# A graph network kernel: W1 folded into the message weights, the first layer's message copy moved from VectorE to ScalarE

## The chip, the cores and the metric

The kernel runs on one core of one Trainium2 chip. The metric is the device time of one execution in microseconds; the runs of one kernel are summed up by their median. Five engines run their own instruction lists and meet at semaphores: TensorE (PE in the profile; PEld is its weight load), VectorE (DVE), ScalarE (ACT), GpSimd (POOL) and SyncE (SP), which here only issues DMAs.

## The reference

A graph of N = 12,500 nodes with 64 features and 400,000 edges; three layers of message passing with an MLP before and after the sum over edges.

```python
h = jnp.maximum(_layernorm(x, axis=-1), 0.0)
for l in range(L):                       # L = 3
    def mlp(z):
        return jnp.maximum(z @ W1[l] + b1[l], 0.0) @ W2[l] + b2[l]
    msgs = mlp(h[col])
    agg = jax.ops.segment_sum(msgs, row, num_segments=N)
    h = mlp(h + agg)
return x + (h @ Wf + bf)
```

The message of a node does not depend on the edge, so `agg` is C · mlp(h), where C is the 12,500 × 12,500 matrix that counts the edges between two nodes.

## The kernel before

**Stages.** (1) Until about 50 us the edges are packed, the windows of edges found, x is normalised. (2) The **build**, about 51 to 899 us: C is made as a dense matrix of 4-bit counts and stored in DRAM, in 196 steps, k = 0 to 195 (`for k in range(BUILD * HG)`, written out once for each engine). From k = 32 on, the build also multiplies the first layer's messages with the finished part of C. (3) The **tail** of layer 1, about 899 to 1008 us. (4) Layers 2 and 3, about 1008 to 2092 us: for each, 7 stretches of 1,792 destination nodes; a stretch runs over 14 chunks of 7 tiles of source nodes (`multiply_stretch`). In the code layers are l = 0, 1, 2.

**A step of the build.** VectorE compares keys with iotas (`make_hots`, L772: first the narrow table of words, then the wide one of rows) and transposes the counts of step k-2 (`turn_counts`, L780). GpSimd multiplies the narrow table by weights (`weigh`, L649). TensorE multiplies the two (`multiply_group`, L1399, 32 products in two halves). ScalarE copies each half out of PSUM (`keep_batch`, L1205, two per step, then the small L1208). VectorE's transpose of step k waits for these copies, and `make_hots` of step k+2 for the products of step k.

**Beside it, in steps 0 to 27, the first layer's messages**, 13 blocks m of 512 nodes each (the last has 128). In an even step ScalarE normalises (`make_h0`, L1145, 8 instructions, up to step 18; two in step 20) and copies the transposed block (`keep_h0`, L1179); TensorE transposes (L1384) and makes the message of the block before (`make_message`, L1418). In an odd step TensorE makes the hidden values (L1410) and ScalarE adds b1 and takes the ReLU (L1275, L1276). VectorE, at the end of odd step k = 2m+3, adds b2 to message m while it copies it out of PSUM (`keep_message`, L799) and takes its peak (L803). Each engine works through its list in order. The peak over all blocks fixes the scale with which messages are split into two fp16 parts (`parts`).

**An MLP between sums and messages.** The sums over C of a stretch lie in two PSUM banks. VectorE scales them into `zP` (`read_sums`, L909 in layer 1, L912 after). TensorE multiplies by W1 (step "u" of `mlp_stage`, L1519, 4 products of 64×64 by 448 columns), VectorE adds the node's own hidden value `hT` (`add_own`, L923), ScalarE takes the ReLU (`epilogue`, L1298), TensorE makes the next layer's own values ("own", L1527, with the fused W2·W1) and the next messages ("m0", "m1", L1547). TensorE does these between chunks of the next stretch, so the products with C (L1435) cover the other engines. At the end of layer 3 nothing follows, and the steps come one after the other.

**Weights.** At k = 38 and 39 (`FUSE_AT`) TensorE turns W2 (`turn_weights`), ScalarE copies it (`copy_weights`, L1220), TensorE multiplies it with the next W1 (`multiply_weights`).

Of the kernel before, what the change touches and what calls it, by code (L numbers as in the profile page):

```python
# [9 lines left out]
ACT = mybir.ActivationFunctionType  # L10
AX = mybir.AxisListType
ds = bass.ds

P = 128
# [105 lines left out]
def gnn_kernel(nc, x, src, dst, W1, b1, W2, b2, Wf, bf, out):  # L120
    ctx = ExitStack()
    with ctx:
# [30 lines left out]
        b2row = sb("b2row", [P, L, D], F32)  # L153
        bfrow = sb("bfrow", [P, D], F32)
# [82 lines left out]
        assert at <= ARENA  # L237
        win_words = win.rearrange("p t c -> p (t c)")
# [23 lines left out]
        def kept_sums(st, b):  # L262
# [37 lines left out]
            "counts_unpacked", "chunks_multiplied", "counts_used", "sums_kept", "sums_done", "sums_read", "u_done", "u_added", "u_kept", "own_done", "own_kept", "v_kept",  # L300
            "weights_turned", "weights_copied", "weights_multiplied", "weights_fused", "m_done", "m_kept", "x_again", "out_done", "out_made", "out_read", "out_stored",
# [93 lines left out]
        def exchanged(u, b):  # L395

            return b * min(u // SB, ROUNDS - 2) % 2
# [287 lines left out]
        def _(dve):  # L685
# [109 lines left out]
            def keep_message(m):  # L795
                n = min(MB, HALF_T - m * MB)
                dve.wait_ge(s["message0_done"], m + 1)
                to = halves[:, m * MB:m * MB + n, :, :]
                v.tensor_tensor(to, ps[:, 2, 0:n * P].rearrange("p (k w d) -> p k w d", w=2, d=D),  # L799
                                b2row[:, 0:1, :].unsqueeze(1).to_broadcast([P, n, 2, D]), ALU.add).then_inc(  # L800
                    s["message_kept"], 1)
                dve.wait_ge(s["message_kept"], m + 1)
                v.tensor_reduce(peak[:, m:m + 1], to, AX.XYZ, ALU.max, apply_absolute_value=True).then_inc(  # L803
                    s["peak_found"], 1)
# [95 lines left out]
            def read_sums(l, i):  # L900

                g = i + l * SB
                for b in range(SBB):
# [7 lines left out]
                    else:  # L911
                        v.tensor_scalar(zP[:, cols], ps[:, b, 0:NB], scal[:, l, 6:7], None, ALU.mult).then_inc(  # L912
                            s["sums_read"], 1)

            def add_own(l, i, b):

                g = i + l * SB
                if l:
                    dve.wait_ge(s["own_kept"], 2 * l * SB)
                else:  # L920
                    dve.wait_ge(s["hidden0_kept"], BLOCKS)
                dve.wait_ge(s["u_done"], g * 2 + b + 1)
                v.tensor_tensor(U[:, b * NB:(b + 1) * NB], ps[:, 4 + b, 0:NB], hT[:, ds(i * SBH + b * NB, NB)],  # L923
                                ALU.add).then_inc(s["u_added"], 1)

            def finish(l, i, w):
# [4 lines left out]
                if l < L - 1:  # L931
                    dve.wait_ge(s["m_done"], g * 2 + 2)
                    to = halves[:, ds(i * 7 + first, n), :, :]
                    v.tensor_tensor(to, bank, b2row[:, l + 1:l + 2, :].unsqueeze(1).to_broadcast([P, n, 2, D]),  # L934
# [16 lines left out]
            def stretch(l, i, before, last=False):  # L951

                read_sums(*before)
                first = before[0] < l
                if l == 1 and first:
                    unpack(i, l, 1, 0)
                    finish(0, SB - 2, 0)
                    finish(0, SB - 2, 1)
                    lower_parts(1, 4)
                for c in range(1, CH):  # L960
                    if not (l == 1 and first and c == 1):
                        unpack(i, l, c, 0)
                    if c in (2, 3):
                        add_own(*before, c - 2)
# [25 lines left out]
            for k in range(BUILD * HG):  # L990
# [12 lines left out]
                if k >= 3 and k % 2 == 1 and k // 2 - 1 < BLOCKS:  # L1003
                    keep_message(k // 2 - 1)
# [9 lines left out]
                if k == FUSE_AT + 2:  # L1014
                    dve.wait_ge(s["weights_fused"], 1)
# [8 lines left out]
            for i in range(SB):  # L1024
                n = ROUND * (UNITS - SB + i)
                if i:
                    read_sums(0, i - 1)
                    add_own(0, i - 1, 0)
                    add_own(0, i - 1, 1)
# [20 lines left out]
            add_own(L - 1, SB - 1, 0)  # L1050
            add_own(L - 1, SB - 1, 1)
# [53 lines left out]
        def _(act):  # L1105
# [35 lines left out]

            def make_h0(m):
# [66 lines left out]

            def keep_sums(u, b):  # L1210
# [6 lines left out]

            def copy_weights():
                act.wait_ge(s["weights_turned"], 1)
                a.copy(uS[:, 0:3 * P], ps[:, 2, 0:3 * P])  # L1220
# [442 lines left out]
```

## Time and profile before

| | us |
|---|---|
| median of 3 runs | 2105.37 |
| lowest, highest | 2104.68, 2106.91 |
| profiled execution, its own time | 2106.24 |
| its span in the trace | 2104.5 |
| PE busy | 1956.5 (93%) |
| DVE busy | 1402.2 (67%) |
| ACT busy | 869.3 (41%) |
| POOL busy | 551.6 (26%) |

The profiled execution took 1.74 us more than its span. The shares are means over stages with different limits: VectorE is busy nine tenths and more of each slice up to 899 us and about four tenths after, TensorE the other way round. The chain of waits says which engine each stretch hangs on; the timeline gives starts, so that the distance from one start to the next is what an instruction costs its engine (durations overlap by about 0.1 us).

### The profile page before, as it was taken

The page shows a single profiled execution, that of the slowest core. Times are in us where ns is not written, and L with a number is a line of the kernel's source. Part 1 is how long each engine was busy: PE and PEld are TensorE (multiplying, and loading weights), DVE is VectorE, ACT ScalarE, POOL GpSimd, SP SyncE. Part 2 cuts the span into 40 slices and gives each one's busy share as a digit, 9 for nine tenths or more (in the row PEclk, how much of TensorE's full clock was granted, in tenths as well). Part 3 has the DMA queues.
Part 4 walks back from the last instruction along what each step waited for, and adds up shares of the span by engine and source line. Part 5 has one row for each costly group of instructions (what it writes and reads, how often), then busy time and mean ns, then how long its engine had stood idle before and what let it go on. Part 6 is the DMA issues. An engine that isn't in the chain of part 4 may idle for free.

```text
span 2104.5 us, 57794 instructions
## 1 busy us (share of the span) xinstructions
PE 1956.5 (93%) x24911; PEld 1195.1 (57%) x24911; DVE 1402.2 (67%) x1613; ACT 869.3 (41%) x2278; POOL 551.6 (26%) x270
## 2 busy tenths in 40 slices
PE   4566889999999999999999999999999999999998
PEld 3454555555555555555555555555555556555554
DVE  8999999999999999945543343433465434334333
ACT  5986999999999999922200000000010000000000
POOL 2666666666666665600000000000000000000000
PEclk9886999999999999999999999999999999999999
DMA  7356667767776767762553554554554555555452
GB/s 208 87 135 193 187 166 224 202 196 209 202 210 194 204 164 222 193 178 78 170 149 113 171 153 116 177 146 125 162 153 142 166 164 158 156 163 163 141 170 73
DMA packets 332933, 346.21 MB, mean 165 GB/s; under 512 B 21562, under 2 KB 303992, under 8 KB 332184
## 3 DMA queue, kind: packets, MB, share of 16 engines
q1 hardware_dynamic: 327516, 335.59, 55.7%
q0 software_dynamic: 2352, 6.43, 1.1%
q8 instruction: 198, 3.24, 0.7%
q10 hardware_dynamic: 2816, 0.53, 0.2%
q14 instruction: 51, 0.42, 0.1%
HBM read 252.58 MB, written 89.89 MB: 163 GB/s over the span
## 4 chain that ended last, share of the span: by engine, by line
PE 59%; DVE 29%; issue 6%; DMA 2%; ACT 2%; POOL 1%; SPq 0%; DVEq 0%; POOLq 0%; ACTq 0%
PE ps L1435 55%; DVE arena L772 15%; DVE arena L780 7%; DVE arena L814 2%; DVE arena L819 2%; POOL arena L649 1%; PE ps L1547 1%; PE ps L1399 1%; PE ps L1519 1%; DMA arena<-in_src_dram 1%; DMA arena<-counts_dram 1%; DVE arena L749 1%; PE ps L1527 1%; DMA counts_dram<-arena 1%; ACT arena L1205 0%
## 5 line engine op out<-in xcount | busy, mean ns | idle before, releaser
L1435 PE MATMUL ps<-arena,parts 128*64 128x448 fp8e4 x16464 | 1608.2, 354 | 4.0 <-DVE parts L860 2.1
L1435 PEld LDWEIGHTS ps<-arena,parts 128*64 128x64 f16 x16464 | 915.7, 110 | 653.7 <-issue 50.3
L896 DVE TENSOR_SCALAR arena<-arena 128x3136 uint16<-128x3136 uint16 x196 | 191.3, 976 | 576.2 <-PE ps L1435 576.2
L649 POOL TENSOR_TENSOR arena<-arena,weight_now 128x416 int32<-128x416 int32 x196 | 480.3, 2451 | 301.2 <-DVE arena L772 299.7
L1298 ACT ACTIVATE arena<-arena 128x448 f32<-128x448 f32 x42 | 23.9, 577 | 976.7 <-DVE arena L923 976.7
L772 DVE TENSOR_TENSOR arena<-row_iota,key_now 128x3584 f16<-128x3584 f16 (+1 forms) x196 | 403.9, 2061 | 0.0
L1205 ACT ACTIVATE arena<-ps 128x800 uint16<-128x800 f32 x392 | 345.8, 894 | 41.7 <-PE ps L1399 41.0
L1399 PE MATMUL ps<-arena 128*128 128x53 fp8e4 x6272 | 204.4, 189 | 93.8 <-POOL arena L649 79.5
L1399 PEld LDWEIGHTS ps<-arena 128*128 128x128 f16 x6272 | 186.8, 98 | 167.1 <-issue 100.8
L1190 ACT ACTIVATE few_far<-row_iota,few_now 128x128 f16<-128x128 f16 x656 | 216.4, 445 | 0.0
L780 DVE STREAM_TRANSPOSE arena<-arena 128x800 int32<-128x800 int32 x196 | 196.7, 1004 | 0.3 <-ACT row_edges L1208 0.3
L897 DVE TENSOR_SCALAR arena<-arena 128x3136 uint16<-128x3136 uint16 x196 | 190.2, 970 | 0.0
L640 POOL PARTITION_ALL_REDUCE scal<-scal x2 | 2.0, 1014 | 629.6 <-DVE scal L839 629.6
L662 POOL PARTITION_ALL_REDUCE good<-good x1 | 0.4, 409 | 557.4 <-DVE good L1048 557.4
L772 DVE TENSOR_TENSOR arena<-word_iota,key_now 128x832 uint16<-128x832 f16 x196 | 114.0, 582 | 0.0
L1196 ACT ACTIVATE arena<-few_far 128x512 f16<-128x512 f16 x164 | 105.3, 642 | 0.0
L814 DVE TENSOR_SCALAR arena<-arena 128x3136 uint16<-128x3136 uint16 x82 | 78.2, 953 | 5.9 <-DMA arena<-counts_dram 5.0
L819 DVE TENSOR_SCALAR arena<-arena 128x3136 uint16<-128x3136 uint16 x82 | 76.6, 934 | 0.0
L1249 ACT ACTIVATE parts<-msg,scal 128x448 f16<-128x448 f32 x42 | 26.0, 672 | 98.8 <-DVE msg L934 55.6
L634 POOL DMA_INDIRECT arena<-edges_dram,start_i x49 | 63.6, 1297 | 8.1 <-issue 6.3
L1215 ACT ACTIVATE msg<-ps 128x448 f32<-128x448 f32 x70 | 40.0, 571 | 28.0 <-PE ps L1435 28.0
L912 DVE TENSOR_SCALAR arena<-ps,scal 128x448 f32<-128x448 f32 x28 | 19.1, 684 | 42.7 <-PE ps L1435 42.6
(145 smaller groups left out, 851.0 us busy)
## 6 DMA issues: line engine op xcount, KB each, us to landing
arena<-counts_dram SPq DMA_DIRECT2D x294, 784.0 KB, 4.8
counts_dram<-arena SPq DMA_DIRECT2D x784, 100.0 KB, 2.1
h_dram<-parts SPq DMA_DIRECT2D x2, 1536.0 KB, 7.2
edges_dram<-arena SPq DMA_DIRECT2D x2, 1400.0 KB
arena<-in_x_dram SPq DMA_DIRECT2D x14, 192.0 KB
out_dram<-arena SPq DMA_DIRECT2D x14, 192.0 KB
arena<-in_dst_dram SPq DMA_DIRECT2D x1, 1400.0 KB
arena<-in_src_dram SPq DMA_DIRECT2D x1, 1400.0 KB
```

The source lines that it names most:

```text
L649: nc.gpsimd.tensor_tensor(pairs, pairs, weight_now[:, h * HW:(h + 1) * HW].unsqueeze(2).to_broadcast([P, HW, WORDS // 2]), ALU.mult).then_ ...
L772: return v.tensor_tensor(out, numbers.rearrange("p (m two) -> p m two", two=2).unsqueeze(1).to_broadcast(shape), key.unsqueeze(2).to_broad ...
L780: v.transpose(ctile[:, k % TURNED, :].bitcast(I32), stage[:, k % 2, :].bitcast(I32)).then_inc(s["counts_turned"], 1)
L814: v.tensor_scalar(spread[:, n % WIDE, 0, :].bitcast(U16), ring0[:, n % RING0, :].bitcast(U16), 0x0F0F, None, ALU.bitwise_and)
L819: v.tensor_scalar(spread[:, n % WIDE, 1, :].bitcast(U16), ring0[:, n % RING0, :].bitcast(U16), 4, 0x0F0F, ALU.logical_shift_right, ALU.bit ...
L896: v.tensor_scalar(spread[:, c % WIDE, 0, :].bitcast(U16), packed, 0x0F0F, None, ALU.bitwise_and)
L897: v.tensor_scalar(spread[:, c % WIDE, 1, :].bitcast(U16), packed, 4, 0x0F0F, ALU.logical_shift_right, ALU.bitwise_and).then_inc(s["counts_ ...
L1190: last = a.activation(few_far[:, c, :], row_iota[:], ACT.Abs, bias=few_now[:, k % HG, c:c + 1])
L1196: a.activation(hot_r[:, k % SLOTS, 0:FEW, :], few_far[:], ACT.Relu, scale=-RK_UNIT, bias=1.0).then_inc(s["few_made"], 1)
L1205: a.activation(to, product(q)[:, :, 0:2 * LP].rearrange("p c (m two) -> p c m two", two=2), ACT.Copy, scale=1.0 / WEIGHT_UNIT)
L1399: last = t.matmul(product(q)[:, c, 0:COLS], hot_r[:, slot, w, :], hot_c8[:, slot, w, 0:COLS], start=True, stop=True)
L1435: last = t.matmul(ps[half(c), b, 0:NB], parts[:, tile, half(part)], spread[:, wide, c ^ exchange, at:at + NB].bitcast(F8), start=start and ...
```

## The change

The message weights of layer l become W2·W1 and their bias b2·W1, so that the sums over C come out already multiplied by W1. `turn_weights` and `copy_weights` move from k = 38 to the place ahead of the first key transpose, and two new steps follow them there, `make_message_weights` (TensorE) and `keep_message_weights` (ScalarE). The "u" step goes. In layers 2 and 3 `read_sums` scales the sums and adds `hT` in one instruction, and `add_own` is left in layer 1 alone, without a wait on TensorE. In steps 3 to 27 of the build TensorE adds the bias of the first layer's message as a product with a row of ones, ScalarE copies the message (`keep_message`), between its two `keep_batch`, and VectorE takes the peak (`peak_of_message`).

```diff
-            def keep_message(m):
+            def peak_of_message(m):
                 n = min(MB, HALF_T - m * MB)
-                dve.wait_ge(s["message0_done"], m + 1)
-                to = halves[:, m * MB:m * MB + n, :, :]
-                v.tensor_tensor(to, ps[:, 2, 0:n * P].rearrange("p (k w d) -> p k w d", w=2, d=D),
-                                b2row[:, 0:1, :].unsqueeze(1).to_broadcast([P, n, 2, D]), ALU.add).then_inc(
-                    s["message_kept"], 1)
                 dve.wait_ge(s["message_kept"], m + 1)
-                v.tensor_reduce(peak[:, m:m + 1], to, AX.XYZ, ALU.max, apply_absolute_value=True).then_inc(
-                    s["peak_found"], 1)
+                v.tensor_reduce(peak[:, m:m + 1], halves[:, m * MB:m * MB + n, :, :], AX.XYZ, ALU.max,
+                                apply_absolute_value=True).then_inc(s["peak_found"], 1)
...
-                        v.tensor_scalar(zP[:, cols], ps[:, b, 0:NB], scal[:, l, 6:7], None, ALU.mult).then_inc(
-                            s["sums_read"], 1)
...
+                        dve.wait_ge(s["own_kept"], 2 * l * SB)
+                        dve.wait_ge(s["own_done"], 2 * g if l < L - 1 else 2 * l * SB)
+                        if l == L - 1:
+                            dve.wait_ge(s["m_done"], 2 * g)
+                        v.scalar_tensor_tensor(U[:, cols], ps[:, b, 0:NB], scal[:, l, 6:7], hT[:, ds(i * SBH + b * NB, NB)],
+                                               ALU.mult, ALU.add).then_inc(s["sums_read"], 1)
+
+            def add_own(i, b):
+
+                dve.wait_ge(s["hidden0_kept"], BLOCKS)
+                dve.wait_ge(s["sums_read"], i * 2 + b + 1)
...
+            def copy_weights():
+                act.wait_ge(s["weights_loaded"], 16 * WEIGHT_LOADS)
+                for l in range(L):
+                    a.activation(b2_wide[:, l, :], ones[0:D, :], ACT.Copy, scale=b2s[0:D, l:l + 1])
+                act.wait_ge(s["weights_turned"], 1)
+                a.copy(turned, ps[:, 2, 0:L * P]).then_inc(s["weights_copied"], 1)
+
+            def keep_message_weights():
+                act.wait_ge(s["message_weights_made"], 1)
+                a.copy(W2b[:], ps[:, 2, 0:L * P].rearrange("p (l c) -> p l c", l=L))
+                a.copy(message_bias[:], ps[:, 1, 0:L * D].rearrange("p (l d) -> p l d", l=L)).then_inc(s["weights_fused"], 1)
...
+            def keep_message(m):
+                n = min(MB, HALF_T - m * MB)
+                act.wait_ge(s["message0_done"], m + 1)
+                a.copy(halves[:, m * MB:m * MB + n, :, :],
+                       ps[:, 2, 0:n * P].rearrange("p (k w d) -> p k w d", w=2, d=D)).then_inc(s["message_kept"], 1)
...
                 keep_batch(2 * k)
+                if k >= 3 and k % 2 == 1 and k // 2 - 1 < BLOCKS:
+                    keep_message(k // 2 - 1)
                 if FEW_FROM <= k + 1 < BUILD * HG:
                     make_few_rows(k + 1)
                 keep_batch(2 * k + 1)
...
+            def make_message_weights():
+
+                pe.wait_ge(s["weights_copied"], 1)
+                for l in range(L):
+                    t.matmul(ps[:, 2, l * P:(l + 1) * P], turned[:, l * P:(l + 1) * P], W1b[:, l, :], start=True, stop=True)
+                    last = t.matmul(ps[:, 1, l * D:(l + 1) * D], b2_wide[:, l, :], W1s[0:D, l, :], start=True, stop=True)
+                last.then_inc(s["message_weights_made"], 1)
...
             def make_message(m):
-                pe.wait_ge(s["hidden0_kept"], m + 1)
+                if m == 0:
+                    pe.wait_ge(s["weights_fused"], 1)
                 if m:
                     pe.wait_ge(s["message_kept"], m)
...
+                t.matmul(ps[:, 2, 0:n * P].rearrange("p (k d) -> p k d", d=D), ones[0:1, :],
+                         message_bias[0:1, 0:1, :].to_broadcast([1, 2 * n, D]), start=True, stop=False)
+                pe.wait_ge(s["hidden0_kept"], m + 1)
...
-                if kind == "u":
-
-                    wait_alone(pe, s["sums_read"], (g + 1) * SBB)
-                    for b in range(SBB):
-                        for r in range(2):
-                            last = t.matmul(ps[half(r ^ b), 4 + b, 0:NB], W1s[half(r), l, :], zP[half(r), b * NB:(b + 1) * NB],
-                                            start=True, stop=True)
-                        last.then_inc(s["u_done"], 1)
-                elif kind == "o":
+                if kind == "o":
```

ScalarE in steps 2 and 3 of the build: from the normalising of block 4 (L1145) to the first hidden value of block 1 (L1275). Before:

```order
L1145 ACTIVATE parts<-msg,stat 128x64 x8
L1179 COPY hT<-ps 128x512
L1205 ACTIVATE arena<-ps 128x16x25x2 x2
L1208 ACTIVATE row_edges<-ps 128x32
L1275 ACTIVATE hT<-ps,b1s 128x512
```

The same place in the changed kernel (L1162, L1196, L1222, L1225, L1294 are the same lines; L1230 is `keep_message`):

```order
L1162 ACTIVATE parts<-msg,stat 128x64 x8
L1196 COPY hT<-ps 128x512
L1222 ACTIVATE arena<-ps 128x16x25x2
L1230 COPY msg<-ps 128x512
L1222 ACTIVATE arena<-ps 128x16x25x2
L1225 ACTIVATE row_edges<-ps 128x32
L1294 ACTIVATE hT<-ps,b1s 128x512
```

The copy of message 0 stands between the two halves of step 3's counts, behind the normalising and the copy of step 2.

TensorE in the tail, from one stretch's sums to the next message products. Before ("u" is L1519, "own" L1527, "m0" and "m1" L1547):

```order
L1435 MATMUL ps<-arena,parts 64x448 x28
L1519 MATMUL ps<-arena,W1s 64x448 x4
L1435 MATMUL ps<-arena,parts 64x448 x28
L1527 MATMUL ps<-arena,W1b 64x448 x4
L1435 MATMUL ps<-arena,parts 64x448 x28
L1547 MATMUL ps<-W2b,arena 64x64 x14
L1435 MATMUL ps<-arena,parts 64x448 x28
L1547 MATMUL ps<-W2b,arena 64x64 x14
```

After (L1473 are the products with C, L1549 is "own", L1569 "m0" and "m1"):

```order
L1473 MATMUL ps<-arena,parts 64x448 x280
L1549 MATMUL ps<-arena,W1b 64x448 x4
L1473 MATMUL ps<-arena,parts 64x448 x28
L1569 MATMUL ps<-W2b,arena 64x64 x14
L1473 MATMUL ps<-arena,parts 64x448 x28
L1569 MATMUL ps<-W2b,arena 64x64 x14
```

The four products of "u" are gone and two runs of products with C have become one.

TensorE ahead of the build's first group, in the changed kernel: from the search for the windows' starts (L1377) to the first key transposes (L1388, L1390), which followed each other directly before:

```order
L1377 MATMUL ps<-row_edges,parts 128x201 x49
L1396 MATMUL ps<-ident,W2b 128x128 x3
L1403 MATMUL ps<-W1b,arena 128x128
L1404 MATMUL ps<-W1s,arena 128x64
L1403 MATMUL ps<-W1b,arena 128x128
L1404 MATMUL ps<-W1s,arena 128x64
L1403 MATMUL ps<-W1b,arena 128x128
L1404 MATMUL ps<-W1s,arena 128x64
L1388 MATMUL ps<-ident,rk_now 128x128
L1390 MATMUL ps<-ident,keys_row 128x128 x2
L1432 MATMUL ps<-arena 128x53 x32
```

The turning of W2 (L1396), which stood at k = 38, and six products that are new (L1403 W2·W1, L1404 b2·W1) now stand ahead of the first key transposes.

## Rows read from the trace of the kernel before

**Rows 1.** Stretches: us; busy us (instructions) of PE, PEld, DVE, ACT, POOL; clock, DMA, GB/s.

```profile
66.00:172.00 106.00, 64.57 (x971) 51.73 (x969) 102.54 (x98) 93.30 (x236) 70.91 (x30) 0.85 0.53 132
300.00:600.00 300.00, 282.70 (x4430) 175.28 (x4428) 297.76 (x283) 277.29 (x744) 189.13 (x88) 1.00 0.72 202
1008.00:1560.00 552.00, 551.61 (x6056) 324.02 (x6056) 236.80 (x293) 34.90 (x62) 0.35 (x1) 1.00 0.50 146
```

**Rows 2.** Timeline, VectorE, 86 to 95 us: start, duration, engine, line, operation, [idle before].

```profile
86.39 0.58 DVE L772 TENSOR_TENSOR arena<-word_iota,key_now 128x832 uint16<-128x832 f16 x1
...
90.02 0.55 DVE L772 TENSOR_TENSOR arena<-word_iota,key_now 128x832 uint16<-128x832 f16 x1
...
94.30 0.69 DVE L803 TENSOR_REDUCE peak<-msg 128x1 f32<-128x512 f32 x1
94.90 0.58 DVE L772 TENSOR_TENSOR arena<-word_iota,key_now 128x832 uint16<-128x832 f16 x1
```

**Rows 3.** Timeline, ScalarE, 91 to 100 us.

```profile
92.53 2.89 ACT L1145 ACTIVATE parts<-msg,stat 128x64 f32<-128x64 f32 x8
...
95.64 1.77 ACT L1205 ACTIVATE arena<-ps 128x800 uint16<-128x800 f32 x2
97.14 0.35 ACT L1208 ACTIVATE row_edges<-ps 128x32 f16<-128x32 f32 x1
...
99.31 0.89 ACT L1205 ACTIVATE arena<-ps 128x800 uint16<-128x800 f32 x1 [0.23 <-PE ps L1399]
```

**Rows 4.** Timeline, GpSimd and TensorE, 95 to 99 us.

```profile
95.63 2.82 POOL L649 TENSOR_TENSOR arena<-arena,weight_now 128x416 int32<-128x416 int32 x1 [2.10 <-DVE arena L772]
98.55 0.63 PE L1399 MATMUL ps<-arena 128*128 128x53 fp8e4 x18 [1.24 <-POOL arena L649]
```

**Rows 5.** Timeline, the first message, ScalarE and VectorE, 66 to 72 us.

```profile
68.03 0.69 DVE L799 TENSOR_TENSOR msg<-ps,b2row 128x512 f32<-128x512 f32 x1 [2.28 <-PE ps L1418]
...
70.94 1.67 ACT L1205 ACTIVATE arena<-ps 128x800 uint16<-128x800 f32 x2
```

**Rows 6.** Timeline, TensorE at the lower clock, 103 to 112 us.

```profile
104.30 2.02 PE L1410 MATMUL ps<-hT,W1b 128*128 128x512 f32 x2 [1.16 <-ACT hT L1179]
107.06 1.60 PE L1399 MATMUL ps<-arena 128*128 128x53 fp8e4 x32 [0.74 <-POOL arena L649]
...
109.37 1.92 PE L1418 MATMUL ps<-W2b,uS 128*128 128x128 f32 x8
```

**Rows 7.** Timeline, before the first histogram, 45 to 50 us.

```profile
45.42 0.48 ACT L1153 COPY keys_row<-arena 128x256 f16<-128x256 f16 x1
...
49.52 0.77 DVE L760 RECIPROCAL stat<-stat 128x98 f32<-128x98 f32 x1 [0.57 <-issue]
```

**Rows 8.** Groups by line: the copy of the turned W2.

```profile
L1220 ACT COPY uS<-ps 128x384 f32<-128x384 f32 x1 | 0.5, 502 | 0.0
```

**Rows 9.** Chain in order of time: one unbroken run in neighbouring stretches, layers 2 and 3.

```profile
1433.88 47.79 PE ps L1435 x504
...
1511.57 47.79 PE ps L1435 x504
...
1972.51 47.79 PE ps L1435 x504
...
2049.16 42.51 PE ps L1435 x448
```

**Rows 10.** Timeline, TensorE between layer 1 and layer 2.

```profile
1008.39 7.17 PE L1435 MATMUL ps<-arena,parts 128*64 128x448 fp8e4 x56 [1.95 <-DVE arena L909]
```

**Rows 11.** Timeline, the end of the last stretch.

```profile
2091.70 0.68 DVE L912 TENSOR_SCALAR arena<-ps,scal 128x448 f32<-128x448 f32 x1 [1.97 <-PE ps L1435]
...
2094.18 1.11 ACT L1298 ACTIVATE arena<-arena 128x448 f32<-128x448 f32 x2 [64.43 <-DVE arena L923]
...
2095.34 0.68 PE L1547 MATMUL ps<-Wfb,arena 64*64 64x64 f32 x28 [1.92 <-ACT arena L1298]
```

**Rows 12.** Timeline, VectorE where the weights were fused.

```profile
231.19 0.98 DVE L814 TENSOR_SCALAR arena<-arena 128x3136 uint16<-128x3136 uint16 x1 [0.85 <-PE ps L1435]
```

## What I expect of the change

> **What bounds the kernel now.** I read the page's chain that ended last first: it runs over VectorE through the build (51 to 899 us) and over TensorE from there on. Then the busy time by stretch [rows 1]: in the middle of the build VectorE works 297.76 of 300 us, in layer 2 TensorE 551.61 of 552 us. Neither has idle time that could take up a delay, so whatever moves VectorE in the build, or TensorE after it, moves the end by as much. The one stretch that needs a closer look is 66 to 172 us, the message phase: VectorE is busy 102.54 of 106 us, and ScalarE, which gets more work there, is already busy 93.30. I therefore took the timeline of one pair of steps apart, engine by engine [rows 2 to 4], then the first message, the start, and the places where TensorE waits late in the kernel.
>
> **The message phase.** Before, a pair of steps costs VectorE 94.90 − 86.39 = 8.51 us [rows 2], with no wait in it. VectorE takes message m in odd step k, and TensorE has made it in step k−1. So nothing of step k itself is waited for.
>
> The change takes the copy off VectorE. Its price there is that of the row of the first message, 0.69 us [rows 5]. But the peak now waits for ScalarE, and ScalarE copies message m behind the first half of step k's counts, which need step k's own histogram product, and behind all that ScalarE has queued from step k−1. Queued behind VectorE's wait are the tables of step k+1, and for those wait GpSimd, TensorE and ScalarE. That closes a loop. From the end of one copy (T) to the end of the next, by distances from start to start:
>
> - the peak until VectorE's next table: 0.60 [rows 2];
> - that table's start until GpSimd starts: 95.63 − 94.90 = 0.73; GpSimd 2.82; TensorE starts 0.10 later, 98.55 [rows 2, 4];
> - TensorE's start until ScalarE takes the first half: 99.31 − 98.55 = 0.76 [rows 3, 4];
> - two halves and the small copy: 97.14 − 95.64 = 1.50, and 0.07 (an estimate, to the next start) [rows 3];
> - eight normalisings and the copy of hT: 95.64 − 92.53 = 3.11 [rows 3];
> - first half of the odd step: 0.75, half of 1.50 [rows 3]; the new copy of 512 columns: 0.65, taken between the 0.69 that VectorE needs for it [rows 5] and the 0.50 of ScalarE's copy of 384 columns [rows 8], with a tenth for the semaphore.
>
> The sum is 11.09 us against 8.51, so 2.6 more a pair. ScalarE's other work of the odd step runs beside the first three items and costs nothing. There are 8 such intervals (even steps 4 to 18). In the other 4 (steps 20 to 26) the normalisings are short or gone, and another way round is longest: peak 0.60, both tables and the transpose of an even step 90.02 − 86.39 = 3.63 [rows 2], then for the odd step's product and first half 0.73 + 2.82 + 0.10 + 0.76 + 0.75, and the copy 0.65: 10.04 us, 1.5 more. To these comes the first message. Before, its copy ended at 68.03 + 0.69 = 68.72; now ScalarE starts that step's first half at 70.94 [rows 5], and the copy ends at 70.94 + 0.75 + 0.65 = 72.34: 3.6 more. Sum: 3.6 + 8 × 2.6 + 4 × 1.5 = 30.4, less 0.3 for the last message, a quarter as wide, and less about 1.0 for waits on TensorE that the measured phase already holds. That is **29 us** if TensorE runs at full clock.
>
> TensorE's new product for the bias (one row by 512 columns, f32) I price as the f32 product of 512 columns. At full clock it hides, since TensorE is done before ScalarE comes. But the mean granted clock in this phase is 0.85 [rows 1], so three tenths of the time are at 1.2 GHz, and there that product takes 2.02 us and a message 1.92 [rows 6]. The way through TensorE then is: 4.25 to the start of the even group, 109.37 − 107.06 = 2.31 to the message, 2.02, 1.92, then 0.76 + 0.75 + 0.65 = 12.7 us a pair. Over all 12 pairs that would be 8 × 1.6 + 4 × 2.7 = 24 on top; three tenths of it are 7, and in 8 pairs about 1 us is free before it bites, so I take 4. The phase costs **33 us**, between 29 and 53. A gain is no end of this range: it would need ScalarE's copy to be ready when VectorE has done its transpose, which the rows exclude.
>
> The Trainium skill says in Perfetto Trace Analysis, Optimizing Scalar/DVE Operations, that where VectorE is saturated, handing some of its work to ScalarE may make sense. VectorE is saturated here, and by that rule this part would gain. What it leaves to be judged is the order of the queues, which the rows above show.
>
> **The start.** ScalarE is free for the first keys at 45.42, and the path to the first table goes through it: VectorE waited 0.57 us for its root at 49.52 [rows 7]. Ahead of that now stand three wide copies of b2 (0.36 each, 2.89 / 8 [rows 3]), the copy of the turned W2, 0.50 [rows 8], TensorE's six f32 products, and two copies, 0.50 and about 0.35. Four 128-column products took 1.92 at the lower clock [rows 6], so three of them and three of half the width take 2.2, or half that at full clock. With a tenth for each of three semaphores this is 4.9 or 3.8. I take **4.6**; turning W2 hides behind the wide copies. At k = 38 the same work goes: VectorE's wait of 0.85 there [rows 12] shrinks, which gives **0.7** back, between 0 and 0.85.
>
> **The "u" step.** A stretch of layer 2 takes 1511.57 − 1433.88 = 77.69 us, one of layer 3 2049.16 − 1972.51 = 76.65 [rows 9]. They differ by the "own" step, which has the same four products as "u": 1.04 us. TensorE does "u" 20 times between products with C, all on its path: 20 × 1.04 = **20.8**. Between layers 1 and 2 it waits 1.95 us for VectorE to read sums [rows 10]. VectorE is late there because `add_own` had waited for "u"; now it adds at once and comes to scale and parts earlier by more than this wait, and the 1.95 go, between 1 and 1.95. At the end nothing covers the steps: from the last read to the last products 2095.34 − 2091.70 = 3.64 [rows 11]; now the read 0.68, a ReLU 0.56 (half of 1.11) and two semaphores, 1.4 in all, so 2.2 go. Together **24.9 us**. Reading with three operands instead of two costs VectorE nothing that TensorE sees: it waits in these layers, and both banks are read one block ahead. If that cover failed, each of 14 stretches would pay up to 0.7.
>
> **Sum.** 33 + 4.6 − 0.7 − 24.9 = +12.0. Against the profiled execution, 2106.24 (its span of 2104.5 and 1.74 around it), that is 2118.2; that execution lies 0.87 above the median, so against 2105.37 it is 2117.4. I forecast **2117.4 us**, slower.
>
> **Rivals.** (A) *TensorE stays at the lower clock through the whole message phase*, because it waits longer between groups: 20 us more, 2137. For it: it does little in each longer pair. Against: the bias product adds work, and before, seven tenths of the phase were at 2.4 GHz. (B) *The copy is covered*, and VectorE only loses work. Then the phase gains 12 × 0.69 = 8.3 instead of losing 33: 2117.4 − 41.3 = 2076, faster, and it is the result of the rule above. It decides at the point where ScalarE ends the copy within the 94.30 − 0.69 − 90.02 = 3.6 us that VectorE needs for an odd step's tables and transpose [rows 2, 5]. Against: at 94.90 VectorE begins an even step and ScalarE, at 95.64, has only come to the counts of the odd step before [rows 2, 3]. (C) *Part of the delay is caught up*: ScalarE, freed from its lag by idling a little in each pair, starts its normalisings earlier than my loop has it, and the phase costs about 20: 2104, no change. Against: its list is in order, and it idles ahead of the counts, not ahead of work that is ready. (D) *"u" is removed but its time isn't*: the read of sums now waits for "own" and the messages of the stretch before, and TensorE waits for it at each stretch's start. 20.8 come back: 2138. Against: those steps end in the fifth chunk of 14.
>
> **Chances.** Forecast 0.65, A 0.12, B 0.07, C 0.12, D 0.04. The bounds of the forecast alone: 29 to 45 in the phase and 3.8 to 4.9 at the start give 2113 to 2130. The range that holds 8 in 10 takes in A and part of C: 2106 to 2137. A measurement of this kernel tells 0.2% (4.2 us) from no change. Faster by more 0.07, within it 0.12, slower 0.81.
>
> **What would show it.** In the changed kernel's timeline, VectorE's peaks should lie 11 us apart up to about step 21, and 10 after, with 3 us of idle time before each, released by ScalarE's copy; ScalarE should wait for TensorE's even groups. The reciprocal should start near 54.1 instead of 49.52 [rows 7]. The stretches of layers 2 and 3 should take 76.65 and 75.6. The wait of 1.95 should be gone, and the last products follow the last read by 1.4. The prediction is wrong if the peaks still lie 8 to 9 us apart (B, C), if they lie 13 apart (A), or if the stretches keep their length (D).

## The result and the profile after

| | before | after |
|---|---|---|
| median of 4 runs, us | 2105.07 | 2136.44 |
| lowest, highest | 2104.68, 2106.91 | 2135.38, 2136.57 |
| ratio after / before, 95% interval | | 1.0146, 1.0129 to 1.0164 |
| span of the profiled execution | 2104.5 | 2134.6 |

The changed kernel is slower by 31.4 us, where I had forecast 12. The direction is as forecast. The size is not: the time is that of rival A, 2137, in which TensorE stays at the lower clock.

The busy time by stretch, the same three as in [rows 1]:

```profile
66.00:172.00 106.00, 75.27 (x670) 50.65 (x668) 64.82 (x59) 76.08 (x190) 48.56 (x22) 0.63 0.34 83
300.00:600.00 300.00, 278.52 (x4333) 173.34 (x4330) 298.44 (x286) 276.49 (x738) 190.12 (x87) 0.99 0.70 196
1008.00:1560.00 552.00, 552.00 (x6254) 325.69 (x6250) 237.26 (x294) 43.41 (x78) 1.76 (x1) 1.00 0.49 146
```

In the message phase every engine but TensorE does less in 106 us than before (VectorE 64.82 against 102.54), since the same work now takes longer. TensorE is busy for 75.27 us against 64.57, with 670 matmuls against 971: fewer instructions and more time. Its mean clock explains that, 0.63 against 0.85 (1.00 is 2.4 GHz, 0.50 is 1.2 GHz). Later in the build and in layer 2 the stretches look as before.

VectorE's 13 peaks by their source line (count, shortest, median and longest duration in ns, first and last start), and below the idle time just before them with what ended it:

```profile
L802 DVE TENSOR_REDUCE peak<-msg x13: 286/686/687, 77.7 to 228.3; 128x1 f32<-128x512 f32 x12, 128x1 f32<-128x128 f32 x1
...
  ACT msg L1230: 62.3, 13
```

From the first to the last peak 150.5 us pass; before, it was 171.87 − 68.75 = 103.1. VectorE waited for ScalarE's copy ahead of each of the 13. One round of the loop, all engines, from one peak to the next:

```profile
103.41 0.69 DVE L802 TENSOR_REDUCE peak<-msg 128x1 f32<-128x512 f32 x1 [4.86 <-ACT msg L1230]
...
104.74 2.82 POOL L653 TENSOR_TENSOR arena<-arena,weight_now 128x416 int32<-128x416 int32 x1 [6.35 <-DVE arena L776]
...
107.65 1.60 PE L1432 MATMUL ps<-arena 128*128 128x53 fp8e4 x32 [3.10 <-POOL arena L653]
...
110.10 2.07 PE L1452 MATMUL ps<-message_bias,ones 1*128 1x512 f32 x2
...
112.10 2.08 PE L1456 MATMUL ps<-W2b,uS 128*128 128x128 f32 x8
...
113.97 1.65 PE L1432 MATMUL ps<-arena 128*128 128x53 fp8e4 x32
114.99 0.85 ACT L1222 ACTIVATE arena<-ps 128x800 uint16<-128x800 f32 x1 [1.57 <-PE ps L1432]
...
115.73 0.57 ACT L1230 COPY msg<-ps 128x512 f32<-128x512 f32 x1
...
116.34 0.69 DVE L802 TENSOR_REDUCE peak<-msg 128x1 f32<-128x512 f32 x1 [5.03 <-ACT msg L1230]
```

Start to start this reads: 103.41, peak; 104.74, GpSimd, after the next table on VectorE; 107.65, TensorE takes up the even group, having idled 3.10 us; 110.10, the bias product; 112.10, the message; 113.97, the odd group; 114.99, ScalarE's first half; 115.73, the copy; 116.34, the peak. From 107.65 until the copy TensorE does not wait once, and each of its rows here has the duration of the lower clock (1.60 for 32 histogram products, 2.07 for the bias, as in [rows 6]). A round is 12.93 us; eight of the twelve have that length within 0.01 us, two are 12.77 and 12.51, and only the last two are shorter, 11.96 and 9.84.

The start of the changed kernel, against [rows 7]:

```profile
45.21 0.23 ACT L1134 COPY rows_before<-ps 128x7 f32<-128x7 f32 x1
...
46.68 0.49 PE L1403 MATMUL ps<-W1b,arena 128*128 128x128 f32 x2 [0.62 <-ACT arena L1149]
...
50.29 0.48 ACT L1153 COPY W2b<-ps 128x384 f32<-128x384 f32 x1 [3.66 <-PE ps L1404]
...
50.88 0.42 ACT L1170 COPY keys_row<-arena 128x256 f16<-128x256 f16 x1
...
54.91 0.77 DVE L764 RECIPROCAL stat<-stat 128x98 f32<-128x98 f32 x1 [5.91 <-ACT stat L1190]
```

The first key copy comes at 50.88 instead of 45.42, and the reciprocal at 54.91 instead of 49.52. VectorE waited for ScalarE's root, and ScalarE for TensorE's six products.

The chain of waits, one run of products with C in neighbouring stretches of layer 2 and of layer 3, against [rows 9]:

```profile
1321.27 58.38 PE ps L1473 x616
...
1397.92 58.38 PE ps L1473 x616
...
1930.35 68.98 PE ps L1473 x728
...
2005.97 68.98 PE ps L1473 x728
```

The distances are 76.65 and 75.62, against 77.69 and 76.65. The end of the last stretch, against [rows 11]:

```profile
2124.12 0.68 DVE L916 SCALAR_TENSOR_TENSOR arena<-ps,scal,hT 128x448 f32<-128x448 f32 x1 [1.97 <-PE ps L1473]
...
2124.84 0.58 ACT L1315 ACTIVATE arena<-arena 128x448 f32<-128x448 f32 x1 [2.07 <-DVE arena L916]
...
2125.47 0.68 PE L1569 MATMUL ps<-Wfb,arena 64*64 64x64 f32 x28 [1.39 <-ACT arena L1315]
```

The last products follow the last read by 1.35 us; before, it was 3.64. TensorE ahead of the first stretch of layer 2, against [rows 10]:

```profile
1043.88 5.49 PE L1473 MATMUL ps<-arena,parts 128*64 128x448 fp8e4 x56
...
1056.36 0.68 PE L1569 MATMUL ps<-W2b,arena 64*64 64x64 f32 x28
1056.97 16.08 PE L1473 MATMUL ps<-arena,parts 128*64 128x448 fp8e4 x168
```

The idle 1.95 us are gone. But more went: 56 products with C take 5.49 us at 1043.88, and the 56 behind that wait had taken 7.17. The stretches of the kernel before show it by the granted clock, 0.98 in the 3 us with the wait in them and 0.50 in the 3 us after:

```profile
1006.00:1009.00 3.00, 1.05 (x34) 0.75 (x28) 3.00 (x6) 3.00 (x7) 0.00 (x0) 0.98 1.10 338
1009.00:1012.00 3.00, 3.00 (x18) 1.91 (x16) 2.96 (x5) 1.11 (x2) 0.00 (x0) 0.50 0.50 147
```

These rows give the whole difference of the spans, 30.1 us, split at the reciprocal, the first peak, the last peak and the start of the tail (900.51 before, 957.30 after, in the chain of waits):

| stretch | forecast | measured |
|---|---|---|
| start, up to the reciprocal | +4.6 | +5.4 |
| reciprocal to the first peak | +3.6 | +3.6 |
| twelve pairs, first to last peak | +29.4 (25.4, and 4 for the clock) | +47.4 |
| last peak to the tail | −0.7 | +0.4 |
| tail to the end | −24.9 | −26.7 |
| sum | +12.0 | +30.1 |

### The profile page after: what moved, and what is told of

It reads as the page before. It is cut to its first block, busy times and chain, and to the rows that moved or that the text cites. A ratio compares the mean times of both kernels' runs of the same rounds, so it can differ in the third digit from the quotient of the medians.

```text
span 2134.6 us, 57532 instructions
## 1 busy us (share of the span) xinstructions
PE 1984.3 (93%) x24781; PEld 1217.5 (57%) x24781; DVE 1379.9 (65%) x1572; ACT 878.3 (41%) x2295; POOL 551.4 (26%) x270
## 4 chain that ended last, share of the span: by engine, by line
PE 62%; DVE 22%; issue 6%; ACT 4%; POOL 2%; DMA 2%; ACTq 1%; SPq 0%; DVEq 0%; POOLq 0%
PE ps L1473 55%; DVE arena L776 12%; DVE arena L784 6%; POOL arena L653 2%; DVE arena L813 2%; PE ps L1432 2%; DVE arena L818 2%; PE ps L1569 1%; ACT arena L1222 1%; PE ps L1456 1%; PE ps L1452 1%; ACT row_edges L1132 1%; DMA counts_dram<-arena 1%; ACTq L1122 1%; DMA arena<-counts_dram 1%
## 5 line engine op out<-in xcount | busy, mean ns | idle before, releaser
L1473 PE MATMUL ps<-arena,parts 128*64 128x448 fp8e4 x16464 | 1603.2, 354 | 3.6 <-DVE parts L859 3.6
L1473 PEld LDWEIGHTS ps<-arena,parts 128*64 128x64 f16 x16464 | 916.0, 110 | 642.1 <-issue 38.6
L1222 ACT ACTIVATE arena<-ps 128x800 uint16<-128x800 f32 x392 | 345.8, 888 | 85.2 <-PE ps L1432 84.6
L1432 PE MATMUL ps<-arena 128*128 128x53 fp8e4 x6272 | 216.0, 192 | 106.5 <-POOL arena L653 80.5
L1432 PEld LDWEIGHTS ps<-arena 128*128 128x128 f16 x6272 | 198.4, 100 | 181.4 <-issue 97.9
L1318 ACT ACTIVATE hT<-ps,b_next 128x448 f32<-128x448 f32 (+1 forms) x28 | 17.8, 635 | 150.0 <-PE ps L1549 150.0
```

Of the source, the lines that this page charges most:

```text
L1222: a.activation(to, product(q)[:, :, 0:2 * LP].rearrange("p c (m two) -> p c m two", two=2), ACT.Copy, scale=1.0 / WEIGHT_UNIT)
L1432: last = t.matmul(product(q)[:, c, 0:COLS], hot_r[:, slot, w, :], hot_c8[:, slot, w, 0:COLS], start=True, stop=True)
L1473: last = t.matmul(ps[half(c), b, 0:NB], parts[:, tile, half(part)], spread[:, wide, c ^ exchange, at:at + NB].bitcast(F8), start=start and ...
```

## Experiments

My theory (L): the peak directly behind ScalarE's copy closes a loop through four engines, its length depends on TensorE's clock, and the loop's waits keep that clock low. The rivals are that the fold of the weights at the start, or the copy on ScalarE as such, or the bias product alone, makes the loss.

**The two halves of the change apart.** First the fold is kept and VectorE copies again, with the folded bias.

```diff
             def peak_of_message(m):
+                dve.wait_ge(s["message0_done"], m + 1)
+                to = halves[:, m * MB:m * MB + n, :, :]
+                v.tensor_tensor(to, ps[:, 2, 0:n * P]...,
+                                message_bias[:, 0:1, :]..., ALU.add).then_inc(s["message_kept"], 1)
...
-                    keep_message(k // 2 - 1)
...
-                t.matmul(ps[:, 2, 0:n * P]..., ones[0:1, :], message_bias[0:1, 0:1, :]..., start=True, stop=False)
...
```

> Undoes the second half of the change alone: VectorE copies the first layer's messages and adds the new bias b2*W1, TensorE's bias product goes, W1 stays in the message weights. Theory L (a loop VectorE, GpSimd, TensorE, ScalarE that closes once a pair of steps costs the time): the peaks lie 8.5 to 8.7 us apart again instead of 12.9, the phase gives back 56.4 - 5.4 = 51.0 us, and the time is 2085. Rival F (the fold itself, by its start and its waits in the later layers, costs a good part): the time stays above 2100.

Measured: 2085.48 us (2084.32 to 2086.15) against 2108.05 of before in the same set, ratio 0.9895, interval 0.9879 to 0.9912. Its peaks by their line:

```profile
L807 DVE TENSOR_REDUCE peak<-msg x13: 286/686/687, 74.8 to 177.8; 128x1 f32<-128x512 f32 x12, 128x1 f32<-128x128 f32 x1
```

No idle time stands under it. From the first to the last it is 103.0 us, the 103.1 of before. The fold alone is a gain of 22.6 us.

Then the other half: the kernel before, its weights left as they were, with the bias product and ScalarE's copy.

```diff
             def keep_message(m):
-                dve.wait_ge(s["message0_done"], m + 1)
-                v.tensor_tensor(to, ps[:, 2, 0:n * P]..., b2row[:, 0:1, :]..., ALU.add).then_inc(s["message_kept"], 1)
...
+                if k >= 3 and k % 2 == 1 and k // 2 - 1 < BLOCKS:
+                    copy_message(k // 2 - 1)
...
+                t.matmul(ps[:, 2, 0:n * P]..., ones[0:1, :], b2row[0:1, 0:1, :]..., start=True, stop=False)
...
```

> The kernel before with ScalarE's copy and TensorE's bias product (with b2) alone, no W1 in the weights. If the parts add: the start stays, the phase costs what it costs in the changed kernel, 51.0 us, and the u steps stay: 2105.1 + 51.0 = 2156. Rival: fold and copy hinder each other in the changed kernel (a shared PSUM bank, weights that come late), then it is clearly under 2150.

Measured: 2156.30 us (2154.49 to 2157.04) against 2105.08, ratio 1.0241, interval 1.0224 to 1.0258. Its peaks:

```profile
L799 DVE TENSOR_REDUCE peak<-msg x13: 286/686/686, 72.4 to 223.1; 128x1 f32<-128x512 f32 x12, 128x1 f32<-128x128 f32 x1
...
  ACT msg L1209: 62.4, 13
```

The copy with its bias product costs 51.2 us, and 150.7 us lie between its first and last peak. The parts add: 51.2 − 22.6 = 28.6 of the 31.4. The 2.8 that are missing are no more than the medians of before in the two sets differ, 2108.05 and 2105.08. So the loss lies in the message phase alone, and the fold has no share in it.

**The peak away from the copy.** ScalarE's copy and TensorE's bias product stay; VectorE takes each peak two steps later.

```diff
-                if k >= 3 and k % 2 == 1 and k // 2 - 1 < BLOCKS:
-                    peak_of_message(k // 2 - 1)
+                if k >= 5 and k % 2 == 1 and k // 2 - 2 < BLOCKS - 1:
+                    peak_of_message(k // 2 - 2)
+                if k == 2 * BLOCKS + 1:
+                    peak_of_message(BLOCKS - 1)
```

> The changed kernel, with VectorE taking the peak of message m one pair of steps later; ScalarE's copy and TensorE's bias product stay. Theory L: nothing of a pair's own step is waited for any more, so the pair goes down to what ScalarE's list takes, 8.5 to 9.1 us, and the time is 2085 to 2093. Rival T (TensorE has become the bound by its own work, f32 products at the lower clock, loop or no loop): the pairs stay above 10.5 us and the time above 2108.

Measured: 2088.99 us (2084.74 to 2089.64) against 2108.05, ratio 0.9905, interval 0.9888 to 0.9922. This is the closest test of the loop: the same work on the same engines, with the peak and its wait moved, and of the 51 us all but 3.5 are gone (2088.99 − 2085.48). What is left of waiting on VectorE is for TensorE (timeline, VectorE):

```profile
108.56 0.64 DVE L802 TENSOR_REDUCE peak<-msg 128x1 f32<-128x512 f32 x1
109.59 0.59 DVE L776 TENSOR_TENSOR arena<-word_iota,key_now 128x832 uint16<-128x832 f16 x1 [0.38 <-PE ps L1434]
...
115.67 0.59 DVE L776 TENSOR_TENSOR arena<-word_iota,key_now 128x832 uint16<-128x832 f16 x1 [2.37 <-PE ps L1434]
```

From the second peak to the ninth the seven distances alternate between 10.8 and 8.0 us, a mean of 9.6 against 8.5; then three are 7.8, and the last two peaks stand in one step. With the bias product on TensorE and a clock of 0.77 from 66 to 172 us, VectorE meets TensorE's group in every second pair. What the copy saves VectorE, 0.7 us a pair, shows only in the last ones.

**Without the bias product.** TensorE makes the message alone, so that the first layer's messages lack their bias; everything else is as in the changed kernel.

```diff
-                t.matmul(ps[:, 2, 0:n * P]..., ones[0:1, :], message_bias[0:1, 0:1, :]..., start=True, stop=False)
...
-                    last = t.matmul(..., W2b[:, 0, :], start=False, stop=c == n - 1)
+                    last = t.matmul(..., W2b[:, 0, :], start=True, stop=True)
```

> The changed kernel without TensorE's bias product; the first layer's messages lack their bias. Theory L: TensorE's way round the loop, 12.9, loses 2.0, and ScalarE's way of about 11.3 bounds the 8 pairs with normalisings, 10.6 the others: 2136.4 - 8 x 1.6 - 4 x 2.3 = 2114. Rival S (ScalarE's list alone is the bound and the bias product is hidden): peaks stay 12.9 apart, time 2136.

Measured in one run: 2116.65 us against 2108.05. Two neighbouring peaks:

```profile
112.86 0.69 DVE L802 TENSOR_REDUCE peak<-msg 128x1 f32<-128x512 f32 x1 [3.37 <-ACT msg L1230]
...
124.13 0.69 DVE L802 TENSOR_REDUCE peak<-msg 128x1 f32<-128x512 f32 x1 [3.37 <-ACT msg L1230]
```

Eight rounds take 11.27 us each (within 0.02), 1.66 less than 12.93: the product lies on the path while the clock is low. That the length was expected at about 11.3, and stays the same where the message takes 1.92 us (at 119.41) and 1.44 (at 130.68), fits ScalarE's list as what bounds it now. But without it the kernel still loses to the one before, and the wait for ScalarE stays, so the product is a part of the loss, not the loop. The clock is not simply a matter of how long TensorE waits: here it idles 4.07 and 4.24 us ahead of the even groups at 117.10 and 128.37, where the changed kernel idles 3.10 and 3.79 (at 107.65 and 120.58), and yet its mean clock from 66 to 172 us is higher, 0.76. Each of these even groups runs at the lower clock (1.60 us), but by the odd group the clock is back (1.06 at 121.12, 0.99 at 131.97).

**Is it the clock?** Sixteen small products whose results nobody reads are set ahead of each even group, behind a wait for the hidden values, where TensorE idles; then 26 of them.

```diff
+                if k % 2 == 0 and 1 <= k // 2 <= BLOCKS:
+                    pe.wait_ge(s["hidden0_kept"], k // 2)
+                    for n in range(16):
+                        t.matmul(ps[:, 0, 0:P], ident16[:], ident16[:], start=True, stop=True)
                 multiply_group(k)
```

> The changed kernel with 16 idle fp16 products of 128 columns on TensorE in each even step of the message phase, in the gap in which it waits for GpSimd, so that it works more of the time. Their results are not used. Theory L with the clock as its second cause: the granted clock in the phase goes from 0.6 to near 1, the peaks lie 11.1 to 11.3 us apart (8 pairs) and 10.1 to 10.3 (4 pairs), time 2110 to 2115. Rival S (the clock does not matter to the loop): clock up or not, the peaks stay 12.9 apart and the time at 2136 or above.

Measured in one run: 2125.45 us, 17.4 over the 2108.05 of before, where the changed kernel is 31.4 over; I had expected 2110 to 2115. Its mean clock from 66 to 172 us is 0.74, where I had expected near 1. The distances between the peaks alternate; TensorE, then VectorE's peaks:

```profile
101.09 2.07 PE L1452 MATMUL ps<-message_bias,ones 1*128 1x512 f32 x2
103.09 2.08 PE L1456 MATMUL ps<-W2b,uS 128*128 128x128 f32 x8
...
109.84 1.07 PE L1523 MATMUL ps<-ident 128*128 128x128 f16 x16 [1.36 <-ACT uS L1295]
...
112.98 1.12 PE L1452 MATMUL ps<-message_bias,ones 1*128 1x512 f32 x2
114.03 1.16 PE L1456 MATMUL ps<-W2b,uS 128*128 128x128 f32 x8
```

```profile
94.40 0.69 DVE L802 TENSOR_REDUCE peak<-msg 128x1 f32<-128x512 f32 x1 [3.35 <-ACT msg L1230]
...
107.33 0.69 DVE L802 TENSOR_REDUCE peak<-msg 128x1 f32<-128x512 f32 x1 [5.03 <-ACT msg L1230]
...
118.28 0.69 DVE L802 TENSOR_REDUCE peak<-msg 128x1 f32<-128x512 f32 x1 [3.05 <-ACT msg L1230]
```

From 94.40 to 107.33 the round has the lower clock's durations, 2.07 and 2.08, and takes 12.93 us. From 107.33 to 118.28 the durations are 1.12 and 1.16, and it takes 10.95. Here are both lengths of the loop in one trace, with the same instructions in them (the sixteen fillers included): the lower clock costs 1.98 us a round. Of the first eight rounds four take 12.93, three 10.95 and one 11.26. An alternation could also come from GpSimd's gathers, which stand in every second even step, so the next run adds fillers and changes nothing else (26 in place of 16).

> As filled, with 26 idle products instead of 16. In filled the pairs alternated: 10.95 us where TensorE ran at full clock, 12.93 where it did not. If the clock is what parts them, more work in the gap makes most pairs 10.95 (10 at the end) and the time comes to 2112 to 2118; if the alternation has another cause (every second pair has a gather on GpSimd), it stays and the time is 2125 or, for the longer idle work, more.

Measured in one run: 2123.48 us against 2105.08, again not the 2112 to 2118 expected if the clock is the cause. From 66 to 172 us:

```profile
66.00:172.00 106.00, 77.81 (x1001) 59.59 (x1001) 70.07 (x62) 81.22 (x207) 53.42 (x23) 0.85 0.37 91
```

The clock is now 0.85, the distances between the first nine peaks are 11.51, 10.95, 10.96, 11.75, 11.83, 10.95, 11.63 and 10.96, and none is 12.93. The alternation was the clock's. The total gains little, as the fillers cost time themselves. From the reciprocal to the first peak it is now 82.90 − 56.60 = 26.3 us instead of 22.8 (26.9 with sixteen): there they and their wait stand in front of an even group that was ready. And the clock still falls in some rounds, now during the fillers; in the round from 116.32 to 128.07 (11.75 us) they take 2.90 us, where they take 1.62 at full clock (at 107.36), and hold the group up, but the clock is back before the bias product:

```profile
118.31 2.90 PE L1523 MATMUL ps<-ident 128*128 128x128 f16 x26 [1.82 <-ACT uS L1295]
...
122.76 1.12 PE L1452 MATMUL ps<-message_bias,ones 1*128 1x512 f32 x2
```

**The copy's place in ScalarE's list**: ahead of both halves of the counts instead of between them.

```diff
-                keep_batch(2 * k)
                 if k >= 3 and k % 2 == 1 and k // 2 - 1 < BLOCKS:
                     keep_message(k // 2 - 1)
+                keep_batch(2 * k)
```

> The changed kernel with ScalarE's copy of the message ahead of both halves of the step's counts. The loop stays but does not pass the odd step's histogram. At the lower clock TensorE's way is 4.25 + 2.31 + 2.02 + 1.92 + 0.65 = 11.15 us a pair, ScalarE's 4.25 + 1.0 + 1.57 + 3.11 + 0.65 = 10.6: peaks 11.2 apart, time 2136.4 - 12 x 1.7 = 2116. If the copy's place did not matter (a bound by TensorE's total work): 12.9 apart, 2136.

Measured in one run: 2111.65 us against 2105.08, 6.6 over before instead of 31.4. Timeline, the even group on TensorE and the copy with its peak:

```profile
105.45 0.99 PE L1432 MATMUL ps<-arena 128*128 128x53 fp8e4 x32 [1.59 <-POOL arena L653]
...
110.80 0.59 ACT L1230 COPY msg<-ps 128x512 f32<-128x512 f32 x1
...
111.42 0.69 DVE L802 TENSOR_REDUCE peak<-msg 128x1 f32<-128x512 f32 x1 [2.31 <-ACT msg L1230]
```

The copy no longer waits for the odd group, and of the first eight rounds three take 10.2 us and five 11.4, where I had expected 11.2. In the one shown, which is of 10.2, the even group at 105.45 runs in 0.99 us, at full clock; in the round before it, of 11.4, it takes 1.59 (at 94.03). Against the changed kernel's rounds less the 1.7 each that I expected, the first eight are 1.5 us shorter and the last four 2.8, which together are the 4.3 under 2116: in parts of the rounds the clock is better than my estimate had it. A loop of the same kind remains, and this one run is still above all seven of before (2103.47 to 2106.94).

**A version that beats both**: VectorE copies, and the fold is moved off the path at the start. ScalarE makes the wide b2 in its wait for the norm, TensorE turns the first keys before it multiplies the weights, and ScalarE copies the results behind the normalising of block 0.

```diff
...
-            copy_weights()
-            keep_message_weights()
...
+            copy_weights()
             act.wait_ge(s["norm_made"], 1)
             make_h0(0)
+            keep_message_weights()
...
-            make_message_weights()
             turn_keys(0)
+            make_message_weights()
...
```

> vector_copy with the weight fold off the path ahead of the first table: ScalarE does copy_weights while it waits for the norm and keep_message_weights after the first normalisings, TensorE makes the products after the first key transposes. The fold's place costs 5.6 us by the trace (ScalarE goes from its last start count to its first key copy in 5.7 us instead of 0.04). Theory: of those only the two copies, 0.7, are left, so 2085.5 - 4.9 = 2080.6, and it beats both kernels. Rival: the first message, for which VectorE waits anyway, takes over what the first table gains, and the time stays at 2085.

Measured: 2081.65 us (2081.05 to 2082.15) against 2105.08, ratio 0.9889, interval 0.9872 to 0.9905. Timeline of its start:

```profile
45.49 0.48 ACT L1172 COPY keys_row<-arena 128x256 f16<-128x256 f16 x1
...
49.30 0.97 ACT L1152 ACTIVATE arena<-ones,b2s 64x128 f32<-64x128 f32 x3
49.42 0.77 DVE L764 RECIPROCAL stat<-stat 128x98 f32<-128x98 f32 x1 [0.20 <-ACT stat L1192]
50.17 0.45 ACT L1154 COPY arena<-ps 128x384 f32<-128x384 f32 x1
...
51.66 2.76 ACT L1164 ACTIVATE parts<-msg,stat 128x64 f32<-128x64 f32 x8 [1.03 <-DVE stat L770]
...
54.81 0.48 ACT L1158 COPY W2b<-ps 128x384 f32<-128x384 f32 x1 [0.40 <-PE ps L1406]
```

The first key copy is back at 45.49 and the reciprocal at 49.42, as before; the fold's copies at 49.30, 50.17 and 54.81 lie in or behind ScalarE's waits. The span is 2079.3 us, 3.3 under that of the first experiment (2082.6). The two ratios, 0.9889 and 0.9895, overlap, so that the runs do not tell how much the later place brings; that both beat before and after is clear.

## Why the prediction missed

**The failed step** is the share of the lower clock in the message phase. I had both lengths of the loop: 11.09 us at full clock and 12.7 at the lower, and the runs give 10.95 and 12.93. (Most of the 0.2 is that ScalarE takes up its first half 1.02 us behind the odd group's start, where I had the 0.76 of the full clock.) With eight pairs at 10.95 and the last four as the filled kernel has them (9.88, 9.88, 9.99, 9.85), the twelve would come to 127.2 (an estimate, as the clock is low in part of the last two), 24.1 more than before, where I had 25.4. What I mis-sized was the term "three tenths of it are 7 … so I take 4". It was worth 150.5 − 127.2 = 23.3 us, the "24 on top" that I had worked out for the lower clock all through. Where I had put 4, that is 19.3 too little; the loop at full clock gives 1.3 back (24.1, not 25.4), and the pairs cost 18.0 more than forecast, the sum 18.1. I took the 0.85 of before as if it belonged to the phase. It belonged to a kernel in which TensorE waited less. The change put waits of 3 to 4 us ahead of its even groups and so brought the lower clock itself: filling these waits brought full-clock rounds back. Rival A named this and I gave it 0.12, since "the bias product adds work". The product did add busy time, and the clock fell all the same; without the product it is higher, 0.76.

**The start**: 5.4 where I had 4.6. The six products took 50.29 − 46.68 = 3.6 us, not 2.2 or half of it; I had taken half a price for the products of half the width; the last two pairs in the trace took 0.72 us for the full width and 0.62 for the half (48.85 − 48.23). The wide copies were cheaper, 0.29 each and not 0.36, which makes up a part.

**The first message**: 3.6, as forecast. **The weights at k = 38**: I forecast 0.7 back. The wait of 0.85 us did shrink, to 0.36 in the first experiment, but the runs do not show that the time did. From the last peak to the tail the first experiment takes 727.5 us against the 728.6 of before, the copy-only kernel, which leaves the weights at k = 38, takes 727.7, and the changed kernel 729.0. Waits for transfers differ by as much between the traces: at the second load of counts behind the last peak VectorE waits 2.21 us in the changed kernel and 0.67 in the one before (timeline, VectorE).

```profile
251.59 0.98 DVE L813 TENSOR_SCALAR arena<-arena 128x3136 uint16<-128x3136 uint16 x1 [2.21 <-DMA arena<-counts_dram]
```

**The "u" step**: 1.04 and 1.03 us a stretch, as forecast, 20.8 in all. The last products follow by 1.35 where I had 1.4. The wait between the layers was worth 3.6, not 1.95: 1.95 of idling and 7.17 − 5.49 = 1.7 for the clock that it had cost. The copy-only kernel, which keeps the wait, repeats both, 1.94 and 7.17. That is the same omission as above with the opposite sign: a wait of TensorE has a second price in the work that follows it.

**The rivals.** A is what happened, shown by the durations in the rounds and by the two filled kernels. B, the copy is covered, is refuted: the copy with its bias product costs 51.2 us instead of saving 8.3. The Trainium skill's advice to hand work of a saturated VectorE to ScalarE (Perfetto Trace Analysis, Optimizing Scalar/DVE Operations) does not pay here: VectorE is rid of one instruction of 0.69 us a pair and waits 62.3 us in all for the engine that got the work. C, that a part of the delay is caught up, is refuted: at full clock, where ScalarE's list sets the length, the rounds take 10.95 us against my 11.09 and 9.85 to 9.99 against my 10.04, so at most 0.2 less. D is refuted by the stretches. For the clock the same page says, under Matmul Optimizations, that the matmul engine "dynamically scales power based on utilization", so that matmuls should execute back to back in batches. The trace agrees in what the waits did, 0.63 with idle 3 to 4 us in each round and 0.85 with 26 fillers in that place, though the 0.76 without the bias product, with longer waits, does not follow from the waits alone; it also shows that more busy time is no sign of a faster clock, as 75.27 us of it stand beside 0.63.

What stays open: why sixteen fillers raise the clock in just every second round (of the rounds shown, TensorE had idled 1.06, 1.83 and 1.18 us ahead of the even group of the slow one, and 1.36 and 0.67 ahead of that of the fast one), why without the bias product it comes back sooner after longer waits, and whether the 1.7 us between the layers, read from traces alone, would come out so in a kernel that takes away that wait and nothing else.

## What to carry to other kernels

Before work is moved from a full engine to an idler one, follow who waits for the moved result, and what is queued behind that wait: here one peak placed directly behind another engine's copy closed a loop over VectorE, GpSimd, TensorE and ScalarE, and cost 51 us with its bias product; the same copy and product with the peak two steps later cost 3.5. When a change lengthens TensorE's waits, price all its work in that stretch at the lower clock as well, and treat the clock that the old profile shows as a result of the old waits. Where a small setup must run first, look for the wait that hides it before giving it a place in the queue.

## What the runs showed of the hardware

I had not expected that TensorE could be busy for more of the time (75.27 of 106 us against 64.57) and yet be granted less clock (0.63 against 0.85). Busy time counts the slow products nearly twice as long (2.07 against 1.12 us for the bias), so in a loop through TensorE the lower clock raises its own busy share. Nor had I expected the step to be so clean: with sixteen fillers, seven of the first eight rounds took 10.95 or 12.93 us, with the same instructions in them. And one wait of 1.95 us, in a stretch where TensorE otherwise hardly idled, was followed by 56 products at 7.17 us instead of 5.49, in two kernels.
